# A tile's input load split between two DMA queues: 120 partitions from GpSimd, 8 from SyncE

### What does this kernel compute?

```python
PAIRS = np.array(list(combinations(range(32), 2)))
v_i = feature_emb[:, PAIRS[:, 0], :]
v_j = feature_emb[:, PAIRS[:, 1], :]
proj = jnp.einsum('bpd,ped->bpe', v_i, W)
return proj * v_j
```

### What does the change do?

The load of the next tile's fields is issued as two transfers, each with its own semaphores. GpSimd issues partitions 0 to 119 ahead of its multiplies of a tile, after waits that stand for the last reads of the buffer, and SyncE issues partitions 120 to 127 where it issued all 128. GpSimd's head for the second tile goes out with no wait at the start of the kernel. TensorE waits for both parts. GpSimd's loop over pairs of tiles is unrolled.

```diff
+V_POOL = 120
...
-        v_loaded = [sem(f"v_loaded{b}") for b in range(2)]
+        v_head_loaded = [sem(f"v_head_loaded{b}") for b in range(2)]
+        v_tail_loaded = [sem(f"v_tail_loaded{b}") for b in range(2)]
...
                     if c == (1 if is_first(r, b) else 0) and not last:
-                        sp.dma_start(v[1 - b][:, padded(0, F)], emb_rows[s + 1]).then_inc(v_loaded[1 - b], 16)
+                        sp.dma_start(v[1 - b][V_POOL:P, padded(0, F)],
+                                     emb_rows[s + 1, V_POOL:P]).then_inc(v_tail_loaded[1 - b], 16)
...
-                    pe.wait_ge(v_loaded[nb], (nr + nb) * 16)
+                    pe.wait_ge(v_head_loaded[nb], (nr + nb) * 16)
+                    pe.wait_ge(v_tail_loaded[nb], (nr + nb) * 16)
...
-            def super_tile(r, b):
+            def load_head(s):
+                b = s % 2
+                if s >= 2:
+                    pool.wait_ge(unit_read[NS - 1], s - 1)
+                    if s >= 3:
+                        pool.wait_ge(relief_ready, (s - 2) * NR)
+                nc.gpsimd.dma_start(v[b][0:V_POOL, padded(0, F)],
+                                    emb_rows[s, 0:V_POOL]).then_inc(v_head_loaded[b], 16)
+
+            for s in range(TILES):
+                if s + 1 < TILES:
+                    load_head(s + 1)
                 for t in range(NS):
-                    if relieved(r, b, t):
-                        multiply(r, b, t)
-
-            super_tile(0, 0)
-            super_tile(0, 1)
-            with pool.Fori(1, TILES // 2) as r:
-                super_tile(r, 0)
-                super_tile(r, 1)
+                    if relieved(s // 2, s % 2, t):
+                        multiply(s // 2, s % 2, t)
```

### Where does the old version spend its time?

One profiled execution on the slowest core, in us unless ns is written; L12 is line 12 of the kernel. 1 busy time (PEld: TensorE's weight loads), 2 busy tenths in 40 slices (PEclk: granted clock), 3 DMA queues, 4 the chain that ended last, 5 costly groups with the idle time before them and its releaser, 6 DMA issues.

```text
span 692.1 us, 9245 instructions
## 1 busy us (share of the span) xinstructions
PE 598.9 (87%) x3704; PEld 317.3 (46%) x3704; DVE 468.6 (68%) x586; ACT 215.1 (31%) x246; POOL 282.9 (41%) x158
## 2 busy tenths in 40 slices
PE   6989999898979988798897979989798898979970
PEld 3545555444445453444544545444454544435440
DVE  2868878576766767577576766758577586766760
ACT  3452333232323222332332323223232233223220
POOL 0001646263543534345353543535345264443530
PEclk9999999999999999999999999999999899999995
DMA  8999999999999999999999999999999999999994
GB/s 316 418 420 377 402 432 404 429 427 435 427 420 430 423 433 419 424 435 417 432 396 431 410 423 434 405 429 395 435 425 404 418 393 438 428 428 432 430 429 183
DMA packets 20753, 285.20 MB, mean 412 GB/s; under 512 B 2304, under 2 KB 2304, under 8 KB 6528
## 3 DMA queue, kind: packets, MB, share of 16 engines
q1 hardware_dynamic: 19152, 282.08, 97.1%
q10 hardware_dynamic: 1584, 2.88, 1.1%
HBM read 24.90 MB, written 260.05 MB: 412 GB/s over the span
## 4 chain that ended last, share of the span: by engine, by line
PE 44%; DMA 40%; ACT 5%; POOL 4%; DVE 2%; issue 1%; SPq 0%; ACTq 0%; DVEq 0%
DMA out_dram<-out_chunk 36%; PE proj L283 34%; PE turned L262 8%; POOL out_chunk L363 4%; DMA out_dram<-w_stage 3%; ACT out_chunk L330 3%; PE turned L246 2%; ACT s_turned L322 2%; DVE out_chunk L393 1%; DMA w_stage<-w_dram 1%; DVE w_stage L393 1%; ACT w_stage L330 1%; SPq L225 0%; ACTq L344 0%; SPq L207 0%
## 5 line engine op out<-in xcount | busy, mean ns | idle before, releaser
L283 PE MATMUL proj<-w_turned,s_turned 64*128 64x320 f32 (+15 forms) x2944 | 524.8, 487 | 63.0 <-DVE out_chunk L393 46.7
L393 DVE TENSOR_TENSOR out_chunk<-proj,v 128x768 f32<-128x768 f32 (+15 forms) x401 | 338.4, 885 | 183.9 <-PE proj L283 125.2
L283 PEld LDWEIGHTS proj<-w_turned,s_turned 64*128 64x128 f32 x2944 | 249.5, 189 | 281.8 <-issue 121.6
L363 POOL TENSOR_TENSOR out_chunk<-out_chunk,v 128x1024 f32<-128x1024 f32 (+5 forms) x120 | 230.1, 1917 | 337.6 <-ACT out_chunk L330 337.6
L330 ACT COPY out_chunk<-proj 128x1024 f32<-128x1024 f32 (+5 forms) x120 | 108.9, 908 | 269.7 <-PE proj L283 165.4
L393 DVE TENSOR_TENSOR w_stage<-proj,v 128x896 f32<-128x896 f32 (+7 forms) x185 | 130.7, 759 | 19.9 <-DMA out_dram<-w_stage 12.3
L322 ACT COPY s_turned<-turned 128x1024 f32<-128x1024 f32 x64 | 64.8, 1013 | 106.7 <-PE turned L262 105.3
L262 PEld LDWEIGHTS turned<-identity,v 128*128 128x128 f32 x512 | 59.1, 148 | 50.6 <-issue 50.6
L262 PE MATMUL turned<-identity,v 128*128 128x128 f32 x512 | 74.9, 293 | 5.1 <-DMA v<-emb_dram 5.0
L363 POOL TENSOR_TENSOR w_stage<-w_stage,v 128x640 f32<-128x640 f32 (+2 forms) x30 | 52.0, 1732 | 47.9 <-ACT w_stage L330 47.9
L330 ACT COPY w_stage<-proj 128x640 f32<-128x640 f32 (+2 forms) x30 | 24.8, 827 | 54.1 <-PE proj L283 54.1
## 6 DMA issues: line engine op xcount, KB each, us to landing
out_dram<-out_chunk SPq DMA_DIRECT2D x16, 2688.0 KB, 17.0
out_dram<-out_chunk SPq DMA_DIRECT2D x16, 2432.0 KB, 19.0
out_dram<-out_chunk SPq DMA_DIRECT2D x16, 2304.0 KB, 22.1
out_dram<-out_chunk SPq DMA_DIRECT2D x9, 2912.0 KB, 22.5
out_dram<-out_chunk SPq DMA_DIRECT2D x8, 3040.0 KB, 22.3
out_dram<-w_stage SPq DMA_DIRECT2D x8, 3040.0 KB, 22.0
out_dram<-w_stage SPq DMA_DIRECT2D x7, 2912.0 KB, 22.5
out_dram<-out_chunk SPq DMA_DIRECT2D x8, 2496.0 KB, 18.3
```

What stands on the lines that cost most here:

```text
L283: last = pe.matmul(proj[:, t % UNITS, half, at * HD:(at + n) * HD], s_turned[rows, window // TURNED, window % TURNED, :], w_turned[rows, p ...
L363: nc.gpsimd.tensor_tensor(product, product, v[b][:, padded(j, n)], ALU.mult).then_inc(relief_ready, 1)
L393: last = nc.vector.tensor_tensor(by_parity(chunk(r, b, t)[:, to:to + n * D]), proj[:, t % UNITS, :, at * HD:(at + n) * HD], by_parity(v[b] ...
```

### How fast was the old version?

| What | Value |
|---|---|
| median of three runs | 694.88 us |
| the profiled execution / its span | 694.26 us / 692.1 us |
| PE busy | 598.9 us (87%) |
| DVE busy | 468.6 us (68%) |
| POOL busy | 282.9 us (41%) |
| ACT busy | 215.1 us (31%) |
| SyncE's DMA queue (q1) | 282.08 MB, packets' time 97.1% of 16 engines' span |
| HBM read / written | 24.90 MB / 260.05 MB |
| mean DMA rate over the span | 412 GB/s |

### Faster or slower?

The edit cost 1.8% of the run time.

The changed kernel takes 707.15 us (706.39 to 707.27) against 694.66 us for the kernel before on the same chip: a ratio of 1.0181, with a 95% interval from 1.0169 to 1.0193, or 12.5 us more. The profiled execution spans 703.7 us where the one before spanned 692.1 us.

A forecast was written before the change was run, and what follows sets the result against it. The stores were taken to bound the kernel, at 420 GB/s without a pause. From 695 us, 16 saved (7 drain, 9 steady stretch) and 1 lost for GpSimd's issue and the start gave 680 us, range 667 to 695.

The forecast's parts named there:

- nobody waits for the fields: Load of the next tile's fields: no engine starves, as it takes a median 21.9 us inside a 41.4 us tile.
- an earlier landing is worth nothing: Load of the fields: neither landing earlier nor freeing SyncE's 1.1 us of issue gains anything by itself.
- one lagging DMA engine paces the kernel: Stores: one or two engines are some 8 us behind at the end; buffers wait for all, so the laggard paces.
- the engine without rows would be the laggard: GpSimd's 120-row load: one engine gets none, spared most of 64 KB of 1.08 MB per tile; if the laggard, lag goes.
- The 7 us of drain: After the last store's issue: the last 8 us hold 0.26 MB, 0.6 us when spread, so some 7 us go.
- the 9 us of the steady stretch: Steady stretch: 447 instead of 420 GB/s would save 36 us; PE's busy time and waits leave 9 us.
- The way to the other side: Relieved engine is not the laggard, which carries tail rows too: 0.3 us times 15, plus 2.4 us; slower, chance 0.14.
- The prediction's 2.4 us for that place: Start of the kernel: 1 MB of load goes ahead of the weights, costing 2.4 us.
- GpSimd's issue was estimated at 1.1 us: GpSimd's issue, estimated like SyncE's 1.1 us, delays its first multiply of a tile; with the start, about 1 us net.

### Why was the prediction wrong?

It forecast 680 us, faster, and 707.15 us were measured. The main cause is the cut of the load into a head of 120 rows on GpSimd's queue and a tail of 8 on SyncE's: with all 128 rows on GpSimd's queue and the rest of the change left in, the kernel took 694.74 us, as before the change (694.96).

- That nobody waits for the fields, and that an earlier landing is worth nothing, was right. Sent whole by GpSimd, the load lands a median of 14.4 us after its issue instead of 20.5 us, and the time is the same.
- That one lagging DMA engine paces the kernel was right. With the load left whole and eight spare rows copied beside it, which gives eight engines, the laggard among them, one packet of 8 KB (0.31 us) more per tile, the kernel took 699.37 us instead of 694.70: 4.7 us for 15 packets, their full length. In the changed kernel one engine reports each store some 10 us after the others from the middle of the run on, and it works without a gap.
- The step that failed is the one that the gain hung on: that the engine without rows would be the laggard. No row of the profile named the engines. The laggard kept eight rows of the head, as its packets show, and it was one of the eight engines that take a row of the tail, as its report of the tail shows, some 9 us after the other seven. So it got one packet more per tile and not eight fewer. With the tail sent as two transfers of four rows, which leaves the laggard out, the kernel took 701.98 us, 5.2 us less than the change. The 7 us of drain and the 9 us of the steady stretch, which made up the gain, never came. (That the laggard is the same engine with and without the cut is inferred: the trace does not number the engines, but others with the same rows are not late.)
- The way to the other side that the prediction gave, the laggard carrying the tail row too, was the right one, with 0.3 us per tile. Its sum of 702 us fell 5 us short: it has no term for packets that grow longer when the load is cut. Packets of 8 KB in the first head, which goes out at 1.7 us with no wait, took 559 ns on average, against 331 ns when the same load was sent whole, and the rate from 6 to 12 us fell from 386 to 222 GB/s. Holding that first head back until the first tile's first chunk had been read out brought the time to 704.31 us, 2.8 us less, and the third tile's stores ended 2.7 us earlier. The prediction's 2.4 us for that place had the size but not the reason: 1 MB ahead of the weights costs nothing when it isn't cut.
- So of the 12.5 us, 4.7 are the extra packet on the pacing engine and 2.8 the cut head at the start. The remaining 5.0 us were not isolated by a run, but the trace shows where they lie. From the end of the third tile's stores to that of the fourteenth's, 11 tiles, the changed kernel takes 462.4 us and the one with the load sent whole by GpSimd 455.8. The pacing engine, followed packet by packet, spends 3.5 of these 6.6 us on 11 tail packets and 3.6 on its 528 store packets (432.8 against 429.2 us), and 0.4 less on its head rows. The longer stores are 0.33 us per tile, by this estimate 4.9 us in 15 tiles. They are the ones beside the load: some 80 of the 528 run while another engine moves a row of the head, and these took 51 ns longer than an undisturbed packet of their size in the changed kernel and 11 ns longer with the load whole. (Undisturbed is the 20th percentile of the packets of that size in the kernel before.) The averages over all engines, 357 ns for a row of a later head and 447 ns for one of a later tail, do not price this: on the pacing engine these rows took 314 and 320 ns.
- A cut at 112 rows, with seven head rows and one tail row for the pacing engine, still cost 4.2 us (698.89 us), most of it by the end of the third tile, which came 3.5 us later than with the load uncut.
- GpSimd's issue was estimated at 1.1 us; it took 0.57 us and cost nothing, as the uncut load shows, which has it too.

That the longer packets come from engines getting in each other's way at the same part of SBUF is argued and not shown: no row names a port. The Trainium skill's page "DMA: Bandwidth & Descriptors", section "The descriptor swizzle", states that in a transfer over 128 partitions each engine writes the partitions of a single port of SBUF. On GpSimd's queue the packets of the load, 310 ns whole against 357 ns cut, agree with engines that keep out of each other's way when the load is whole. But on SyncE's queue, in the kernel before, the whole load's packets took 372 ns (437 ns when it was cut there), so the cut is not all that makes them long.

### What carries over to other kernels?

Before moving rows from one DMA engine to another, find out which engine is behind and which engines a transfer's rows go to: the reports of a store tell how far an engine is behind, the steps in which a transfer's semaphore climbs tell how many engines carry it and whether the late one is among them, and a run with a few spare rows prices a row. Cutting a transfer of 128 partitions changes the load of every engine and the length of the packets, so compare packet durations and the rate of the stretch, cut and whole, before crediting the balance; and where one engine paces, look at its own packets, as an average over all engines hides them. A drain of one engine at the end shows that it lags, not that a given cut will help it.

### What was not expected?

With the next tile's load sent at the same moment, the DMA engines moved 392 GB/s from 6 to 12 us when it was whole and 222 GB/s when it was cut, with the DMA share at 1.01 and 1.02: the share does not tell a fast packet from a slow one. And the lag of one engine, about 10 us at the end, is there in the kernel before, which issues nothing from GpSimd, and in every run of this study (9.8 to 10.8 us from the first report of the last store to the last). It is not always alone: with the load cut and both parts on SyncE's queue, six other engines report that store 4.8 to 6.6 us after the first.
